# Two graph layers on eight cores: new instruction orders on four engines, new PSUM tenants, and two bias rows moved into the weight transfers

## The chip, the cores and the metric

The kernel runs on the 8 cores of one Trainium2 chip. Each core takes 8 of the 64 graphs and works alone; nothing is sent between cores. A core has five engines with a queue each, which work through their queues in order and wait for each other by semaphores: TensorE (PE in the profile; its weight loads are PEld), VectorE (DVE), ScalarE (ACT), GpSimd (POOL) and SyncE (SP), which here only starts transfers. Products land in PSUM, eight banks of 128 partitions by 512 floats (`bank[0]` to `bank[7]`). The time is the device time of the slowest core in microseconds (us), median of several runs.

## What is computed

For each of 64 graphs with 128 nodes and 128 features there are two layers with residuals. Cut to its core, and in float32:

```
h  = relu(layernorm(x));   a = (epsilon*I + adj) @ h                 # layer one
y  = a @ W1 + b1;          y = silu(y * rsqrt(mean(y^2) + 1e-6) * rms_weight)
x1 = x + y @ W2 + b2
h2 = relu(layernorm(x1))                                             # layer two
c  = relu(bn1(conv1(h2)))                                            # 1x1 convolution over features
xc = relu(bn2(conv2(c)) + h2)                                        # 17 taps over the nodes
s  = h2 @ w_se.T + b_se;   A = exp(-|s_i - s_j|^2);   m = relu(h2 @ w_msg.T + b_msg)
r, z, n = gates of a GRU cell with input [xc, A @ m] and state h2
out = x1 + (1 - z) * n + z * h2
```

The kernel multiplies exp by `adj_in` and not by a mask of ones, since the reference hands the adjacency to the second layer as its mask.

## The kernel before, in words

A core's 8 graphs are two groups `g` of four graphs (512 columns) and four pairs `a` of two graphs (256 columns). Layer one goes by pairs. Most of layer two goes by groups.

Layer one, for each pair: DVE takes the moments of x (`layernorm1`), POOL the inverse deviation and the shift (`layernorm1_scale`, L1215 to 1228), ACT applies them (`layernorm1_relu`), POOL adds epsilon to the diagonal of adj (`adjacency_eps`), PE multiplies (`aggregate`) and DVE copies the result (`aggregated`). The mean square of `a @ W1 + b1` is not taken from the 512 hidden features, but as a quadratic form: PE computes the Gram matrix of W1 once (`gram_matrix`, from the transfer `w1t`), ACT copies it (`gram_copy`), and then, for each pair, PE's `quadratic`, DVE's `quadratic`, PE's `mean_square`, DVE's `mean_square_eps`, POOL's `inverse_rms`, PE's `rms_rows` (which spreads the value over the partitions) and ACT's `inverse_rms_row` follow each other. `w1(a, c)` is the product with the c-th block of W1; blocks 2 and 3 go to the bank from which the row was read, so they wait for `rms_row_ready`. DVE's `v_of(a, c)` adds b1 and multiplies by the row, ACT's `silu_of` follows, PE's `w2(a, j)` is the second product for graph j of the pair, and DVE's `residual1` adds it to `x_b2`, which POOL made of x and b2 (`x_plus_b2`).

Layer two: `layernorm2` (DVE), `layernorm2_scale` (POOL), `layernorm2_relu` (ACT), and two transposes on PE (`h2_by_features`; `kept_by_features` for x1). Products in layer two whose errors matter run on float32r operands, split into a high and a low part: `exact` makes three products (L333, L334, L337: high by high weight, high by low weight, low by high weight). ACT makes the high parts of the weights (`split_high`), DVE the low ones (`split_low`, L946); the convolution also needs sums of neighbouring taps (`sum_taps`, L954, of which again a high and a low part is made). The 17 taps are computed on even and odd nodes apart, as three half convolutions p0, p1 and p2 of 9, 8 and 9 taps (`conv2_p0_tap(g, nth)` and so on). `seeds` gives s, `distance_operands` (four instructions on ACT) and `distances` the distances, `exponential` (ACT) and `masked` (DVE) the matrix, `messages`, `message_sum` and `message_relu` m, `gather` A @ m. The names `r_of_h2`, `z_of_nmp`, `n_of_xc` and so on are the three gates' products with h2, A @ m and xc. The tail of a group is `tanh_r_of`, `reset`, `n_input`, `tanh_n_of`, `h2_minus_n`, `tanh_z_of`, `z_part`, `output` and the transfer of the output.

`keep_warm(n)` multiplies zeros by ones, n times, into a bank that nobody reads: eight times before anything is there, then 3, 3 and 1 times in the opening, and four narrow ones before `h2_by_features(0)`.

What sets the order: each engine's queue is a list written out by hand, PE's at L553 to 723, ACT's at L834 to 904, DVE's at L1120 to 1216, POOL's at L1268 to 1290. A bank has many tenants in turn (the tables at L59 to 72); where the next tenant's own inputs don't imply that the last one has been read, PE's list holds a bare `pe.wait_ge(...)`. SP starts all loads at once, in the order of L308 to 324; the weights travel as lots of columns (`W_COLS`, `LOADS`, L31 to 43), each core's in one DRAM tensor. b2 and b_msg travel apart, as rows broadcast to 128 partitions:

```
load_weights("w2")
load_weights("layer1")
sp.dma_start(b2_sb[:], b2.partition_broadcast(P)).then_inc(b2_loaded, 16)
...
sp.dma_start(b_msg_sb[:], b_msg.partition_broadcast(P)).then_inc(b_msg_loaded, 16)
```

Of the kernel before, what the change touches and what calls it, by code (L numbers as in the profile page):

```python
# [12 lines left out]
P = 128  # L13
CORES = 8
GRAPHS = 64
PER = 4
# [4 lines left out]
HC = 4  # L21
TAPS = 17
# [8 lines left out]
W_COLS = {"w1t": HC * (P + 1), "w1": HC * P, "w2": HC * P, "msg": P, "conv1": P, "se": P, "hh": 3 * P, "conv2": TAPS * P,  # L31
          "ih": 6 * P, "tap_sums": (TAPS - 1) * P // 2}
W_AT = {}
for _name in W_COLS:
# [5 lines left out]
LOADS = {"w1t": (W_AT["w1t"], W_AT["w1"]), "w1": (W_AT["w1"], W_AT["w2"]), "w2": (W_AT["w2"], W_AT["msg"]),  # L40
         "layer1": (W_AT["msg"], W_AT["conv2"]), "conv2_a": (W_AT["conv2"], CONV2_MID), "conv2_b": (CONV2_MID, W_AT["ih"]),
# [29 lines left out]
IN_BANK = (4, 7)  # L71
GRAM_BANK, BIAS_BANK = 1, 0
# [6 lines left out]
def build(nc, lots, vectors, b_msg, b2, out):  # L79
    with ExitStack() as ctx:  # L80
# [10 lines left out]
        b_msg_sb = sb("b_msg_sb", [P, P])  # L91
        b2_sb = sb("b2_sb", [P, P])
# [78 lines left out]
        vec_loaded, b_msg_loaded, b2_loaded = sem("vec_loaded"), sem("b_msg_loaded"), sem("b2_loaded")  # L171
# [123 lines left out]
        def _(sp):  # L295
# [24 lines left out]
            sp.dma_start(b2_sb[:], b2.partition_broadcast(P)).then_inc(b2_loaded, 16)  # L320
# [3 lines left out]
            sp.dma_start(b_msg_sb[:], b_msg.partition_broadcast(P)).then_inc(b_msg_loaded, 16)  # L324
# [6 lines left out]
        def _(pe):  # L331
# [225 lines left out]
            keep_warm(3)  # L557
            gram_matrix()
            aggregate(0)
            keep_warm(3)  # L560
            quadratic(0)
            w1(0, 0)
            w1(0, 1)
            aggregate(1)
            keep_warm(1)
            mean_square(0)
            quadratic(1)
            w1(1, 0)
            aggregate(2)
            mean_square(1)  # L570
            rms_rows(0)
            w1(1, 1)
            quadratic(2)
            w1(0, 2)
            w1(0, 3)
            aggregate(3)
            mean_square(2)
            rms_rows(1)
            pe.wait_ge(b1_mean_sq_ready, 1)
            w1(2, 0)  # L580
            quadratic(3)
            w1(1, 2)
            w1(1, 3)
            rms_rows(2)
            pe.wait_ge(gram_ready, 1)
            w1(3, 0)
            mean_square(3)
            w1(3, 1)
            w1(2, 1)
            w2(0, 0)  # L590
            rms_rows(3)
            w2(0, 1)
            w2(1, 0)
            pe.wait_ge(x1_ready, 1)
            kept_by_features(0)
            w1(2, 2)
            w1(2, 3)
            w1(3, 2)
            w1(3, 3)
            w2(1, 1)  # L600
            keep_warm(4, conv1_ps(0))
            h2_by_features(0)
            kept_by_features(1)
            w2(2, 0)
            pe.wait_ge(x1_ready, 2)
            messages(0)
            w2(2, 1)
            conv1(0)
            h2_by_features(1)
            w2(3, 0)  # L610
            pe.wait_ge(x1_ready, 3)
            seeds(0)
            w2(3, 1)
            messages(1)
            pe.wait_ge(c1_ready, 1)
            kept_by_features(2)
            conv1(1)
            pe.wait_ge(kept_ready, 1)
            n_of_h2(0)
            h2_by_features(2)  # L620
            pe.wait_ge(x1_ready, 4)
            z_of_h2(0)
            pe.wait_ge(msg_sum_ready, 1)
            r_of_h2(0)
            seeds(1)
            pe.wait_ge(c1_ready, 2)
            conv2_p1_tap(0, 0)
            pe.wait_ge(gh_n_ready, 1)
            conv2_p0_tap(0, 0)
            conv2_p1_tap(0, 1)  # L630
            h2_by_features(3)
            conv2_p1_tap(0, 2)
            conv2_p0_tap(0, 1)
            conv1(2)
            conv2_p0_tap(0, 2)
            conv2_p1_tap(0, 3)
            conv2_p0_tap(0, 3)
            conv2_p1_tap(0, 4)
            conv2_p0_tap(0, 4)
            pe.wait_ge(dist_ops_ready, 1)  # L640
            distances(0)
            conv2_p0_tap(0, 5)
            conv2_p1_tap(0, 5)
            conv2_p0_tap(0, 6)
            conv1(3)
            pe.wait_ge(c1_ready, 3)
            n_of_h2(1)
            conv2_p1_tap(0, 6)
            pe.wait_ge(exp_ready, 1)
            seeds(2)  # L650
            conv2_p1_tap(0, 7)
            seeds(3)
            pe.wait_ge(c1_ready, 4)
            conv2_p1_tap(1, 0)
            conv2_p0_tap(0, 7)
            conv2_p1_tap(1, 1)
            conv2_p0_tap(0, 8)
            conv2_p1_tap(1, 2)
            pe.wait_ge(gh_n_ready, 2)
            conv2_p0_tap(1, 0)  # L660
            conv2_p2_tap(0, 0)
            conv2_p0_tap(1, 1)
            conv2_p2_tap(0, 1)
            conv2_p0_tap(1, 2)
            conv2_p2_tap(0, 2)
            conv2_p0_tap(1, 3)
            conv2_p2_tap(0, 3)
            conv2_p0_tap(1, 4)
            conv2_p2_tap(0, 4)
            conv2_p0_tap(1, 5)  # L670
            conv2_p2_tap(0, 5)
            conv2_p0_tap(1, 6)
            conv2_p2_tap(0, 6)
            conv2_p0_tap(1, 7)
            conv2_p2_tap(0, 7)
            conv2_p0_tap(1, 8)
            conv2_p2_tap(0, 8)
            conv2_p2_tap(1, 0)
            conv2_p1_tap(1, 3)
            conv2_p2_tap(1, 1)  # L680
            pe.wait_ge(p1_ready, 1)
            distances(1)
            conv2_p2_tap(1, 2)
            pe.wait_ge(dist_ops_ready, 2)
            messages(2)
            conv2_p2_tap(1, 3)
            messages(3)
            conv2_p2_tap(1, 4)
            conv2_p1_tap(1, 4)
            pe.wait_ge(conv_sum_ready, 1)  # L690
            gather(0)
# [4 lines left out]
            conv2_p1_tap(1, 7)  # L696
            conv2_p2_tap(1, 7)
            r_of_nmp(0)
            conv2_p2_tap(1, 8)
            r_of_xc(0)  # L700
            pe.wait_ge(exp_ready, 2)
            n_of_nmp(0)
            pe.wait_ge(msg_sum_ready, 2)
            gather(1)
            n_of_xc(0)
            pe.wait_ge(nmp_lo_ready, 1)
            r_of_h2(1)
# [12 lines left out]
            kept_by_features(3)  # L720
# [5 lines left out]
        def _(act):  # L726
# [121 lines left out]
            silu_of(0, 2)
            silu_of(0, 3)
# [39 lines left out]
            p1_scaled(0)
            distance_operands(1)  # L890
            exponential(1)
            conv2_high(0)
            message_relu(1)
            gathered_high(0)
            p1_scaled(1)
            tanh_r_of(0)
            gathered_high(1)
            conv2_high(1)
            tanh_n_of(0)
            tanh_z_of(0)  # L900
            tanh_r_of(1)
# [5 lines left out]
        def _(dve):  # L907
# [124 lines left out]
            def message_sum(g):  # L1032
                dve.wait_ge(b_msg_loaded, 16)
                dve.wait_ge(msg_done, 2 * g + 2)
                nc.vector.tensor_tensor(msg[:, g], by_graph(bank[MSG_BANK[g]][:]), b_msg_sb[:].unsqueeze(1).broadcast_to([P, PER, P]),
                                        ALU.add).then_inc(msg_sum_ready, 1)
# [84 lines left out]
            epsilon_identity()  # L1121
            bias_terms()
            layernorm1(1)
            derived_vectors()
            aggregated(0)
            layernorm1(2)
            layernorm1(3)
            gram_bias_of()
            quadratic(0)
            aggregated(1)  # L1130
            mean_square_eps(0)
# [222 lines left out]
```

## Time and profile before

| what | value |
|---|---|
| median of 3 runs | 83.24 us (82.59 to 83.43) |
| the profiled execution's own time | 83.16 us |
| its span on the slowest core (core 4) | 81.4 us |
| spans of the eight cores | 80.1 to 81.4 us |
| PE, DVE, ACT, POOL busy | 73.4, 52.5, 44.2, 21.7 us |
| moved by DMA | 4.50 MB |

The profile is of one execution. A span runs from a core's first instruction to its last; the execution's own time also holds what lies around it. Times in the rows count from the start of the core's span. Rows without a core are of core 4.

### The profile page before, as it was taken

How to read it: one execution, taken by the hardware profiler on the slowest of the kernel's cores; microseconds unless marked ns; L12 is line 12 of the kernel's file. 1: busy time of each engine (PE TensorE's matmuls, PEld its weight loads, DVE VectorE, ACT ScalarE, POOL GpSimd, SP SyncE). 2: the span in 40 equal slices, each digit the busy share in tenths (PEclk: the TensorE clock that was granted, in tenths of full speed). 3: DMA queues.
4: the chain of work that ended last, by engine and by line, in shares of the span. 5: the costliest groups of instructions: out<-in, count | busy, mean ns of one | idle time of the engine just before them, and what ended most of it. 6: DMA issues, size and time to landing. Idle time of an engine off the chain costs nothing.

```text
span 81.4 us, 1548 instructions; the slowest of 8 cores (80.1 to 81.4 us)
## 1 busy us (share of the span) xinstructions
PE 73.4 (90%) x480; PEld 66.1 (81%) x480; DVE 52.5 (64%) x159; ACT 44.2 (54%) x88; POOL 21.7 (27%) x39
## 2 busy tenths in 40 slices
PE   2996998999989699999999999999999999999900
PEld 2773986988879597889899998999999998788800
DVE  4750878499999999989760238200269407968980
ACT  4312144649937749695999999900023523554510
POOL 3074749632966060412320002500000052000000
PEclk9999999999999999999999999999999999999995
DMA  0979896991000000000000000000000000000303
GB/s 9 186 112 314 253 239 41 314 378 65 8 0 0 0 0 0 4 0 0 8 0 0 0 4 0 8 0 0 0 4 0 0 8 0 0 0 0 129 0 129
DMA packets 3032, 4.50 MB, mean 55 GB/s; under 512 B 464, under 2 KB 2000, under 8 KB 3024
## 3 DMA queue, kind: packets, MB, share of 16 engines
q1 hardware_dynamic: 2880, 4.39, 20.7%
q8 instruction: 4, 0.07, 0.4%
q10 hardware_dynamic: 144, 0.01, 0.1%
q14 instruction: 4, 0.03, 0.1%
HBM read 3.88 MB, written 0.52 MB: 54 GB/s over the span
## 4 chain that ended last, share of the span: by engine, by line
PE 64%; DVE 14%; DMA 7%; issue 6%; ACT 3%; DVEq 1%; SPq 1%
PE bank L333 13%; PE bank L337 12%; PE bank L334 12%; DMA w_raw<-lots 7%; PE bank L408 5%; PE bank L399 4%; DVE w_lo L946 3%; PE bank L359 3%; PE bank L447 2%; PE bank L454 2%; PE bank L462 2%; DVE v L997 2%; PE bank L416 2%; PE bank L372 2%; PE bank L423 1%
## 5 line engine op out<-in xcount | busy, mean ns | idle before, releaser
L333 PE MATMUL bank<-c_hi,w_hi 128*128 128x248 f32 (+3 forms) x52 | 15.3, 294 | 0.0
L337 PE MATMUL bank<-c_lo,w_hi 128*128 128x248 f32 (+3 forms) x52 | 14.8, 284 | 0.0
L334 PE MATMUL bank<-c_hi,w_lo 128*128 128x248 f32 (+3 forms) x52 | 14.8, 284 | 0.0
L333 PEld LDWEIGHTS bank<-c_hi,w_hi 128*128 128x128 f32 x52 | 9.8, 189 | 0.3 <-issue 0.2
L1222 POOL TENSOR_TENSOR rstd<-var,minus_half 128x2 f32<-128x2 f32 x8 | 6.1, 764 | 14.7 <-DVE var L965 11.5
L334 PEld LDWEIGHTS bank<-c_hi,w_lo 128*128 128x128 f32 x52 | 9.8, 189 | 0.1
L337 PEld LDWEIGHTS bank<-c_lo,w_hi 128*128 128x128 f32 x52 | 9.8, 189 | 0.0
L750 ACT ACTIVATE v<-v,vec 128x256 f32<-128x256 f32 x16 | 7.4, 501 | 4.1 <-DVE v L997 4.1
L345 PE MATMUL bank<-warm_x,warm_w 128*128 128x512 f32 (+1 forms) x19 | 7.9, 558 | 1.6 <-DVE warm_w L1109 1.6
L399 PE MATMUL bank<-agg,w_raw 128*128 128x256 f32 x32 | 8.5, 382 | 0.0
L408 PE MATMUL bank<-w_raw,v 128*128 128x128 f32 x64 | 8.3, 275 | 0.0
L408 PEld LDWEIGHTS bank<-w_raw,v 128*128 128x128 f32 x64 | 7.9, 192 | 0.1
L1259 POOL TENSOR_TENSOR mix_even<-h,p 128x256 f32<-128x256 f32 x2 | 1.5, 764 | 23.3 <-ACT p L798 23.3
L1052 DVE SCALAR_TENSOR_TENSOR even_part<-bank,bn_scale,mix_even 128x256 f32<-128x256 f32 x2 | 1.0, 484 | 9.8 <-PE bank L337 7.2
L997 DVE SCALAR_TENSOR_TENSOR v<-bank,vec,rms_row 128x256 f32<-128x256 f32 x16 | 6.9, 473 | 0.0
L345 PEld LDWEIGHTS bank<-warm_x,warm_w 128*128 128x128 f32 x19 | 5.0, 292 | 2.4 <-DVE warm_w L1109 1.6
L946 DVE TENSOR_TENSOR w_lo<-w_raw,w_hi 128x544 fp32r<-128x544 f32 (+3 forms) x8 | 6.6, 839 | 0.0
L740 ACT ACTIVATE h<-x_in,shift,rstd 128x128 f32<-128x128 f32 x8 | 3.5, 485 | 5.3 <-POOL shift L1225 3.4
L399 PEld LDWEIGHTS bank<-agg,w_raw 128*128 128x128 f32 x32 | 5.7, 190 | 0.6
L794 ACT ACTIVATE kernel_a<-bank 128x512 f32<-128x512 f32 x2 | 1.2, 598 | 7.8 <-PE bank L454 7.8
L729 ACT CAST w_hi<-w_raw 128x1088 fp32r<-128x1088 f32 (+3 forms) x5 | 4.7, 954 | 0.9 <-DVE w_raw L954 0.9
L333 PE MATMUL bank<-h_hi,w_hi 128*128 128x256 f32 (+1 forms) x15 | 5.1, 341 | 0.0
(123 smaller groups left out, 170.6 us busy)
## 6 DMA issues: line engine op xcount, KB each, us to landing
w_raw<-lots SPq DMA_DIRECT2D x2, 544.0 KB, 10.4
w_raw<-lots SPq DMA_DIRECT2D x2, 384.0 KB, 9.2
x_in<-lots SPq DMA_DIRECT2D x4, 128.0 KB, 5.8
adj_in<-lots SPq DMA_DIRECT2D x4, 128.0 KB, 5.6
w_raw<-lots SPq DMA_DIRECT2D x2, 256.0 KB, 6.0
w_raw<-lots SPq DMA_DIRECT2D x1, 258.0 KB, 6.1
out<-tanh_z SPq DMA_DIRECT2D x1, 256.0 KB, 2.0
out<-tanh_z SPq DMA_DIRECT2D x2, 128.0 KB, 1.8
```

The costliest lines, as they stand in the source:

```text
L333: nc.tensor.matmul(out_ps, part(w_hi, name, block_), hi, start=first, stop=False)
L334: nc.tensor.matmul(out_ps, part(w_lo, name, block_), hi, start=False, stop=False)
L337: return nc.tensor.matmul(out_ps, part(w_hi, name, block_), lo, start=False, stop=last)
L345: nc.tensor.matmul(ps, warm_w[:], warm_x[:, 0:ps.shape[1]], start=True, stop=True)
L399: nc.tensor.matmul(hidden_ps(a, c), raw("w1", c), agg[:, a], start=True, stop=True).then_inc(w1_done[a], 1)
L408: last = nc.tensor.matmul(w2_ps(a)[:, graph(j)], v[:, a % 2, c, graph(j)], raw("w2", c), start=c == 0, stop=c == HC - 1)
L729: nc.scalar.copy(w_hi[:, split_cols(lot)], w_raw[:, SPLITS[lot]]).then_inc(hi_ready[lot], 1)
L740: nc.scalar.activation(h1[:, a % 2, j], x_in[:, a, j], ACT.Relu, bias=shift1[:, a, j:j + 1], scale=rstd1[:, a, j:j + 1]).then_inc(h1_ready, 1)
L750: nc.scalar.activation(v[:, a % 2, c], v[:, a % 2, c], ACT.Silu, scale=col(f"rms_{c}")).then_inc(silu_ready[a], 1)
L946: nc.vector.tensor_tensor(w_lo[:, at:at + n], w_raw[:, raw_at:raw_at + n], w_hi[:, at:at + n].bitcast(F32), ALU.subtract).then_inc(lo_read ...
L997: nc.vector.scalar_tensor_tensor(v[:, a % 2, c], hidden_ps(a, c), col(f"b1_{c}"), rms_row[:, a], ALU.add, ALU.mult).then_inc(v_ready[a], 1)
L1222: nc.gpsimd.tensor_tensor(rstd[:, a], var[:, a], minus_half[:], ALU.pow).then_inc(rstd_ready, 1)
```

## The change

What is computed stays, and so do the instructions, apart from six warm products and two transfers.

- b2 and b_msg become 128 columns each (the row repeated on all partitions) of the lots `w2` and `layer1`. The two broadcast transfers, their tensors and their semaphores go; `x_plus_b2` waits for `raw_ready["w2"]`, `message_sum` for `raw_ready["layer1"]`.
- The tables of bank tenants are new, and with them the bare waits in PE's list.
- POOL's scale and shift of a layernorm are two functions now, called one after the other everywhere.
- All four lists are new. In PE's the warm products become 8, 2, 1 and 2.
- DVE makes the sums of taps and most low parts later: those of conv2_b, tap_sums and ih, and the second half of conv2_a's, come behind the last `w1`.

```
-W_COLS = {"w1t": HC * (P + 1), "w1": HC * P, "w2": HC * P, "msg": P, "conv1": P, ...
+W_COLS = {"w1t": HC * (P + 1), "w1": HC * P, "b2": P, "w2": HC * P, "b_msg": P, "msg": P, "conv1": P, ...
...
-FIRST_BANK = (3, 5, 0, 1)
-SECOND_BANK = (2, 4, 6, 7)
-KEPT_BANK = (3, 2)
-SEED_BANK = (0, 0)
-MSG_BANK = (5, 0)
-DIST_BANK = (0, 4)
-NMP_BANK = (3, 0)
-P1_BANK = (4, 7)
-P0_P2_BANK = (3, 6)
-R_BANK = (5, 3)
-Z_BANK = (1, 5, 6)
-HN_BANK = (3, 6)
-IN_BANK = (4, 7)
-GRAM_BANK, BIAS_BANK = 1, 0
+FIRST_BANK = (3, 7, 2, 1)
+SECOND_BANK = (0, 6, 5, 4)
+KEPT_BANK = (3, 1)
+SEED_BANK = (7, 3)
+MSG_BANK = (2, 7)
+DIST_BANK = (5, 7)
+NMP_BANK = (4, 7)
+P1_BANK = (0, 3)
+P0_P2_BANK = (1, 2)
+R_BANK = (0, 7)
+Z_BANK = (6, 6, 4)
+HN_BANK = (2, 0)
+IN_BANK = (3, 5)
+GRAM_BANK, BIAS_BANK = 4, 5
...
-            sp.dma_start(b2_sb[:], b2.partition_broadcast(P)).then_inc(b2_loaded, 16)
-            sp.dma_start(b_msg_sb[:], b_msg.partition_broadcast(P)).then_inc(b_msg_loaded, 16)
...
-                dve.wait_ge(b_msg_loaded, 16)
+                dve.wait_ge(raw_ready["layer1"], 16)
...
-                pool.wait_ge(b2_loaded, 16)
+                pool.wait_ge(raw_ready["w2"], 16)
```

The new lists, several calls to a line ("wait x n" is `pe.wait_ge(x, n)`). PE, after `keep_warm(8)`:

```
bias_squares() keep_warm(2) aggregate(0) gram_matrix() keep_warm(1) quadratic(0) keep_warm(2) mean_square(0)
w1(0,0) aggregate(1) w1(0,1) rms_rows(0) w1(1,0) quadratic(1) w1(0,2) w1(0,3) mean_square(1)
wait b1_mean_sq_ready 1, aggregate(2) w1(1,1) wait gram_ready 1, aggregate(3) quadratic(2) w1(2,0) rms_rows(1)
quadratic(3) mean_square(2) w1(1,2) w1(1,3) w1(2,1) mean_square(3) w2(0,0) rms_rows(2) w2(0,1) w1(2,2) w1(2,3)
w2(1,0) rms_rows(3) w2(1,1) w1(3,0) w1(3,1) w1(3,2) w1(3,3)
h2_by_features(0) w2(2,0) wait x1_ready 1, kept_by_features(0) w2(2,1) h2_by_features(1) kept_by_features(1)
wait x1_ready 2, seeds(0) wait x1_ready 3, messages(0) conv1(0) messages(1) conv1(1) w2(3,0) seeds(1) w2(3,1)
wait c1_ready 2, z_of_h2(0) h2_by_features(2) wait msg_sum_ready 1, n_of_h2(0)
wait x1_ready 4, p0(0,0) wait c1_ready 1, p1(0,0) p0(0,1) p1(0,1) p0(0,2) p1(0,2) p0(0,3) p1(0,3) p0(0,4)
h2_by_features(3) p0(0,5) p1(0,4) p0(0,6) p1(0,5) conv1(2) p1(0,6) p0(0,7) p1(0,7) p0(0,8)
wait dist_ops_ready 1, messages(2) wait kept_ready 1, seeds(2) conv1(3) messages(3) seeds(3)
p2(0,0) wait c1_ready 3, distances(0) p2(0,1) wait gh_n_ready 1, p0(1,0) p2(0,2) p0(1,1) p2(0,3) p0(1,2) p2(0,4) p0(1,3)
wait dist_ops_ready 2, p1(1,0) p0(1,4) p2(0,5) p0(1,5) p2(0,6) p0(1,6) p2(0,7) p0(1,7) p2(0,8) p1(1,1) p0(1,8)
wait msg_sum_ready 2, distances(1) p2(1,0) p1(1,2) p2(1,1) p1(1,3) wait c1_ready 4, gather(0) p2(1,2)
wait p1_ready 1, r_of_h2(0) p2(1,3) p1(1,4) wait exp_ready 2, gather(1) p2(1,4) p1(1,5) p2(1,5) p1(1,6) p2(1,6) p1(1,7)
r_of_nmp(0) p2(1,7) r_of_xc(0) p2(1,8) wait nmp_lo_ready 2, r_of_h2(1) wait conv_sum_ready 1, kept_by_features(2)
wait p1_ready 2, n_of_nmp(0) z_of_nmp(0) n_of_xc(0) r_of_nmp(1) z_of_xc(0) wait tanh_r_ready 1, n_of_h2(1) r_of_xc(1)
wait exp_ready 1, n_of_nmp(1) kept_by_features(3) n_of_xc(1) wait tanh_z_ready 1, z_of_h2(1)
wait nmp_lo_ready 1, z_of_h2(2) z_of_nmp(1) z_of_nmp(2) z_of_xc(1) z_of_xc(2)
```

DVE:

```
layernorm1(0) epsilon_identity() aggregated(0) layernorm1(1) gram_bias_of() bias_terms() quadratic(0) mean_square_eps(0)
layernorm1(2) aggregated(1) layernorm1(3) quadratic(1) v_of(0,0..2) mean_square_eps(1) aggregated(2) v_of(0,3)
aggregated(3) quadratic(2) split_low(layer1) quadratic(3) mean_square_eps(2) v_of(1,0..3) derived_vectors()
mean_square_eps(3) split_low(conv2_a,0) residual1(0) v_of(2,0) v_of(2,1) layernorm2(0) v_of(2,2) v_of(2,3) residual1(1)
layernorm2(1) v_of(3,0) split_low(conv2_a,1) h2_low(0) v_of(3,1) residual1(2) v_of(3,2) v_of(3,3) h2_low(1)
layernorm2(2) message_sum(0) split_low(conv2_b,1) split_low(conv2_b,0) residual1(3) conv1_low(1) conv1_low(0)
conv1_sum(0) layernorm2(3) conv1_sum_high(0) sum_taps() conv1_sum_low(0) kept_of(0) h2_low(2) h2_low(3)
split_low(tap_sums,0) conv1_low(2) split_low(tap_sums,1) conv1_low(3) conv1_sum(1) message_sum(1) conv1_sum_high(1)
masked(0) even_products(0) conv1_sum_low(1) masked(1) odd_columns(0) gathered_low(0) even_columns(0) conv2_relu(0)
split_low(ih) gathered_low(1) conv2_low(0) even_products(1) odd_columns(1) reset(0) even_columns(1) conv2_relu(1)
n_input(0) conv2_low(1) h2_minus_n(0) z_part(0) output(0) reset(1) n_input(1) kept_of(1) h2_minus_n(1) ...
```

ACT, up to the gates (POOL's list is nearly as before, with `inverse_rms(0)` behind `adjacency_eps(1)`, and `layernorm2_scale(0)` and `(1)` ahead of `x_plus_b2(3)`):

```
layernorm1_relu(0) gram_copy() layernorm1_relu(1) inverse_rms_row(0) layernorm1_relu(2) layernorm1_relu(3) silu_of(0,0)
split_high(layer1) silu_of(0,1) silu_of(0,2) inverse_rms_row(1) silu_of(0,3) split_high(conv2_a) silu_of(1,0..3)
inverse_rms_row(2) split_high(conv2_b) silu_of(2,0) inverse_rms_row(3) silu_of(2,1) silu_of(2,2) layernorm2_relu(0)
silu_of(2,3) h2_high(0) h2_full(0) layernorm2_relu(1) silu_of(3,0) silu_of(3,1) h2_high(1) h2_full(1) silu_of(3,2)
silu_of(3,3) conv1_high(0) conv1_high(1) conv1_full(0) conv1_full(1) layernorm2_relu(2) h2_high(2) distance_operands(0)
layernorm2_relu(3) h2_full(2) n_of_h2(0) h2_high(3) split_high(tap_sums) h2_full(3) conv1_high(2) message_relu(0)
conv1_full(2) conv1_high(3) conv1_full(3) distance_operands(1) p1_scaled(0) split_high(ih) exponential(0) exponential(1) ...
```

## Rows read from the trace of the kernel before

**Rows 1.** Spans and mean granted TensorE clock, two of eight cores

```profile
core 0: 80.5 us, clock 1.000
...
core 4: 81.4 us, clock 0.988
```

**Rows 2.** The page: busy time by engine, and low parts among the costliest groups

```profile
PE 73.4 (90%) x480; PEld 66.1 (81%) x480; DVE 52.5 (64%) x159; ACT 44.2 (54%) x88; POOL 21.7 (27%) x39
...
L946 DVE TENSOR_TENSOR w_lo<-w_raw,w_hi 128x544 fp32r<-128x544 f32 (+3 forms) x8 | 6.6, 839 | 0.0
```

**Rows 3.** PE's timeline: start, us, line, operation, count, idle before (0 to 32 us)

```profile
7.76 2.09 PE L359 MATMUL bank<-w_raw 128*128 128x129 f32 x8 [0.67 <-DMA w_raw<-lots]
...
10.35 1.35 PE L345 MATMUL bank<-warm_x,warm_w 128*128 128x512 f32 x3
11.54 0.59 PE L378 MATMUL bank<-agg,gram 128*128 128x256 f32 x2
...
27.27 0.41 PE L423 MATMUL bank<-eye,x 128*128 128x128 f32 x2 [0.63 <-DVE x L1003]
```

**Rows 4.** The chain that ended last: start, us, engine, line, count

```profile
15.07 0.43 PE bank L399 x2
...
15.94 0.37 PE bank L384 x4
16.31 0.27 PE bank L391 x2
...
17.45 0.88 PE bank L399 x4
...
30.30 0.47 PE bank L345 x4
...
36.30 0.12 PE bank L333
...
36.65 0.89 PE bank L408 x8
37.54 0.45 PE bank L447 x4
```

**Rows 5.** Busy time of the engines in stretches of core 4, granted clock, DMA

```profile
18.00:20.00 2.00, 2.00 (x15) 1.65 (x14) 2.00 (x7) 2.00 (x5) 0.21 (x2) 1.00 0.29 105
...
40.00:50.00 10.00, 9.98 (x78) 9.50 (x76) 3.97 (x10) 9.75 (x20) 1.04 (x2) 1.00 0.00 1
50.00:60.00 10.00, 10.00 (x83) 10.00 (x84) 2.71 (x7) 2.70 (x5) 1.66 (x2) 1.00 0.01 2
```

**Rows 6.** Timelines of DVE and PE at the end

```profile
75.39 0.68 DVE L1081 SCALAR_TENSOR_TENSOR tanh_r<-tanh_r,bank 128x512 f32<-128x512 f32 x1
...
76.88 0.28 PE L337 MATMUL bank<-xc_lo,w_hi 128*128 128x256 f32 x1
```

**Rows 7.** Timelines of ACT and DVE in the opening

```profile
5.77 0.88 ACT L740 ACTIVATE h<-x_in,shift,rstd 128x128 f32<-128x128 f32 x2 [3.11 <-POOL shift L1225]
...
10.80 0.42 DVE L978 COPY agg<-bank 128x256 f32<-128x256 f32 x1 [0.43 <-PE bank L372]
```

**Rows 8.** Timelines of POOL and DVE, 19 to 27 us

```profile
19.82 1.10 POOL L1235 TENSOR_TENSOR rms<-mean_sq,minus_half 128x2 f32<-128x2 f32 x1 [1.79 <-DVE mean_sq L990]
...
23.60 0.70 POOL L1235 TENSOR_TENSOR rms<-mean_sq,minus_half 128x2 f32<-128x2 f32 x1 [0.79 <-DVE mean_sq L990]
...
25.02 1.77 DVE L954 TENSOR_TENSOR w_raw<-w_raw 128x1024 f32<-128x1024 f32 x1
```

**Rows 9.** ACT's timeline: first and last of the second distance operations

```profile
50.10 0.66 ACT L787 ACTIVATE dist_l<-bank,vec 32x512 f32<-32x512 f32 x1
...
52.05 0.68 ACT L790 ACTIVATE dist_r<-bank,vec 32x512 f32<-32x512 f32 x1
```

**Rows 10.** DMA in a stretch of core 4: us, granted clock, share of the queues, GB/s

```profile
17.00:18.00 1.00, 1.00 1.03 404
```

**Rows 11.** PE's timeline on core 0, the Gram products

```profile
7.04 1.16 PE L359 MATMUL bank<-w_raw 128*128 128x129 f32 x8 [0.43 <-DMA w_raw<-lots]
```

More of the change, by code:

```diff
@@ L569, in _ @@
[L569 to L573, printed above, removed]
             w1(0, 2)
             w1(0, 3)
+            mean_square(1)
+            pe.wait_ge(b1_mean_sq_ready, 1)
+            aggregate(2)
+            w1(1, 1)
+            pe.wait_ge(gram_ready, 1)
             aggregate(3)
+            quadratic(2)
+            w1(2, 0)
+            rms_rows(1)
+            quadratic(3)
             mean_square(2)
-            rms_rows(1)
@@ L605, in _ @@
             pe.wait_ge(x1_ready, 2)
+            seeds(0)
+            pe.wait_ge(x1_ready, 3)
             messages(0)
-            w2(2, 1)
             conv1(0)
-            h2_by_features(1)
+            messages(1)
+            conv1(1)
             w2(3, 0)
-            pe.wait_ge(x1_ready, 3)
-            seeds(0)
+            seeds(1)
             w2(3, 1)
-            messages(1)
-            pe.wait_ge(c1_ready, 1)
-            kept_by_features(2)
-            conv1(1)
-            pe.wait_ge(kept_ready, 1)
@@ L619, in _ @@
[L619 to L623, printed above, removed]
-            r_of_h2(0)
[L625 to L683, printed above, removed]
@@ L684, in _ @@
-            pe.wait_ge(dist_ops_ready, 2)
-            messages(2)
+            pe.wait_ge(c1_ready, 2)
+            z_of_h2(0)
+            h2_by_features(2)
+            pe.wait_ge(msg_sum_ready, 1)
+            n_of_h2(0)
+            pe.wait_ge(x1_ready, 4)
+            conv2_p0_tap(0, 0)
+            pe.wait_ge(c1_ready, 1)
+            conv2_p1_tap(0, 0)
+            conv2_p0_tap(0, 1)
+            conv2_p1_tap(0, 1)
+            conv2_p0_tap(0, 2)
+            conv2_p1_tap(0, 2)
+            conv2_p0_tap(0, 3)
@@ new lines, in _ @@
+            conv2_p1_tap(0, 3)
+            conv2_p0_tap(0, 4)
+            h2_by_features(3)
+            conv2_p0_tap(0, 5)
+            conv2_p1_tap(0, 4)
+            conv2_p0_tap(0, 6)
+            conv2_p1_tap(0, 5)
+            conv1(2)
+            conv2_p1_tap(0, 6)
+            conv2_p0_tap(0, 7)
+            conv2_p1_tap(0, 7)
+            conv2_p0_tap(0, 8)
+            pe.wait_ge(dist_ops_ready, 1)
+            messages(2)
+            pe.wait_ge(kept_ready, 1)
+            seeds(2)
@@ new lines, in _ @@
+            conv1(3)
+            messages(3)
+            seeds(3)
+            conv2_p2_tap(0, 0)
+            pe.wait_ge(c1_ready, 3)
+            distances(0)
+            conv2_p2_tap(0, 1)
+            pe.wait_ge(gh_n_ready, 1)
+            conv2_p0_tap(1, 0)
+            conv2_p2_tap(0, 2)
+            conv2_p0_tap(1, 1)
+            conv2_p2_tap(0, 3)
+            conv2_p0_tap(1, 2)
+            conv2_p2_tap(0, 4)
+            conv2_p0_tap(1, 3)
+            pe.wait_ge(dist_ops_ready, 2)
```

306 lines of the change are left out of this document (168 added, 138 removed).

## The prediction

> **What bounds the kernel now.** I read the spans of the cores first. The slowest, core 4, is 0.9 us longer than core 0 [rows 1], and it sets the time. The page's first section shows TensorE (PE) busy for nine tenths of the span, with no other engine near it [rows 2]. An average hides stages, so I went through PE's timeline and the chain of waits. The reader should see three parts.
>
> (a) The opening, to 17.45 us: PE waits for w1t, computes the Gram matrix, fills time with warm products, and reaches the first quadratic at 11.54 [rows 3]. Its first two products that need the inverse RMS row, w1(0,2) and w1(0,3), run at 17.45 [rows 4].
>
> (b) 17.45 to 37.54, the rest of layer one. VectorE (DVE) has no free moment in it, 2.00 of 2.00 us in the stretch shown [rows 5], since it also makes the weights' low parts. PE waits for DVE and ScalarE (ACT) and has four warm products of 0.47 us together [rows 4]. The last w2 half ends at 36.65 + 0.89 = 37.54 [rows 4].
>
> (c) From 37.54 to 77.0 (76.88 and the last step of 0.12) PE is dense: 9.98 and 10.00 of 10 us in two stretches, where DVE is busy for only 3.97 and 2.71 [rows 4 to 6]. So DVE's work is piled up in (b), where it delays PE, and thin in (c).
>
> The run of this profile took 83.16 us, 1.76 over its span of 81.4; the median of the runs is 83.24, so the sum below stands for it to 0.1 us.
>
> **What the change does, step by step** (core 4; each time of the new order is my estimate, made by walking the new queues with the durations of before).
>
> Opening. aggregate(0) moves ahead of gram_matrix. Its inputs are there at 6.65 (h1: 5.77 + 0.88) [rows 7], a microsecond before w1t, so it fills idle time. Its copy no longer stands behind derived_vectors on DVE, where it started only at 10.80 [rows 7]. The Gram matrix stays at 7.76 to 9.84 [rows 3], its copy on ACT follows, one warm product of 0.40 covers that copy, and quadratic(0) starts at about 10.3. It takes 0.86 if the array still runs at its lower rate; DVE's product of 256 columns (0.4, as its copy [rows 7]) and the mean square follow, to about 12.2. An addition on DVE and 0.70 on GpSimd (POOL) [rows 8] give the inverse RMS at 13.2. Now w1(1,0) waits for the copy of agg(1), which stands behind layernorm1(2) on DVE: about 13.8. With quadratic(1), 2 x 0.43, w1(0,2) starts at about 14.75 against 17.45, 2.7 earlier. But aggregate(2), mean_square(1), w1(1,1) and quadratic(2) then still lie ahead, three at 0.43 (an aggregate streams as many columns as a w1) and 0.37 [rows 4]: 1.7. Net: 1.0.
>
> Rest of layer one. From w1(0,2) to w1(3,3) the new queue holds 13 w1, 2 aggregates and 2 quadratics (17 x 0.43 = 7.3), 3 mean squares (1.1), 3 row transposes of 0.27 (0.8), and 4 halves of w2 at 0.89 (3.6): 12.8 us [rows 4], to about 27.6. For each product that waits I looked for its input on the other engines and found it there first: rms_row(2) about 0.3 us ahead, the others more. The reason is that DVE makes only two of the eight low-part pieces of L946 ahead of this point; the others and sum_taps come later.
> Then 4 h2 and kept transposes of 0.27 at most, 4 halves of w2, 2 conv1 and 2 seeds (3 steps of 0.12 each) and 2 messages of 0.45 [rows 4], 7.0 us and a little for starts: the last w2 ends at about 34.7, against 37.54. There the new queue is also ahead by messages(1), conv1(1) and seeds(1), 0.45 + 0.36 + 0.36 = 1.2. Gain so far: 2.8 + 1.2 = 4.0. The gaps cross-check it: 1.0 of the opening, 0.47 of warm products, 0.63 of waiting before 27.27 [rows 3], which leaves some 1.9 for the shorter waits of (b).
>
> Layer two. The same products in another order, so 4.0 stays unless PE starts to wait. The tight places by my walk: (i) h2_by_features(3), behind ACT's four distance operations (50.10 to 52.73, 2.63 us [rows 9]) and layernorm2_relu(3): ready some 0.3 ahead; (ii) conv2_p1(1,0), which waits for the second distance operations: 0.2 ahead; (iii) p2(1,0), behind exponential(0) with its table load on ACT and masked(0) and even_products(0) on DVE: 0.5 ahead. An error of up to 0.6 at each costs 0 to 1.8 in all, since whatever stands behind a waiting product on PE waits too; below nothing is excluded, for (c) has no gap to close. I take 0.5, nearer to nothing, because DVE has 6.0 + 7.3 free microseconds in two stretches of (c) [rows 5] for what moves there: three pieces of low parts at a mean of 0.84 [rows 2] and sum_taps, 1.77 [rows 8]. The low part of tap_sums is ready about 0.9 before p2(0,0), that of ih 1.7 before r_of_nmp(0). Gain: 3.5.
>
> Beside DVE's instructions with two inputs in SBUF POOL is slow: inverse_rms took 1.10 beside a low part and 0.70 otherwise [rows 8]. In the new order sum_taps lies beside the scale and shift of layernorm2(3), which feed (i); that is up to 0.6 of the 1.8 and no extra term. The Trainium skill (SBUF — State Buffer, "Who interferes with whom") says that of two such instructions the later one is blocked for the whole length of the earlier. By that rule the shift would wait for all of sum_taps, h2_by_features(3) would be 0.6 late, and the sum would be 79.8 with that charge in place of my 0.5; the 0.4 that inverse_rms lost agrees with it in kind.
>
> Columns of lots. w2 and layer1 grow by 64 KB each, 0.16 us each at 404 GB/s [rows 10], hidden because w2 is first used near 21 and layer1's split starts near 17; without the cover it is 0.3. Of the two broadcasts that go nobody waited for: 0. The new bank tenants add waits on PE (c1_ready before z_of_h2(0), x1_ready before messages(0) and the first tap, msg_sum_ready, kept_ready, tanh_z_ready before z_of_h2(1)), with PE's whole queue behind each; by my walk each is met 0.4 us or more ahead, so 0, and an error falls under the 1.8. Scale and shift, now two steps on POOL, stay adjacent: 0.
>
> Tail. n_input(1), where the chain leaves PE for the last time, starts at 75.39, 6.0 before the end [rows 6]. The products behind n_of_xc(1) are nearly the same, so the tail moves with PE: 0.
> Sum: 83.16 - 4.0 + 0.5 = **79.7 us**.
>
> **Rivals.**
> R1, DVE takes over: conv2_b's low parts now stand ahead of residual1(3), sum_taps ahead of h2_low(2), and (i) to (iii) fail with more behind them. For: by my walk DVE is nearly full from 20 to 46. Against: its 13 free microseconds. It costs the 1.8 and a little more: half the gain, 83.16 - 2.0 = 81.2.
> R2, nothing: PE is the bound, its products are only permuted, and gaps of the same size come back elsewhere: 83.2. For: the nine tenths. Against: the waits named above have a known cause, which goes.
> R3, slower: the array's rate. Of 19 warm products six go, and products that ran at the higher rate may run at the lower one. The granted clock reads 1.00, the 2.4 GHz level, in every stretch shown, but core 4's Gram products took 2.09 where core 0's took 1.16 [rows 3, 11], and its three warm ones behind them still 0.40 apiece: core 4 worked at half rate until about 11.5, after PE had stood idle before the Gram matrix. Each microsecond of full-rate work done at half rate costs one more. It decides from 3.5 us of such work, seven of time, beyond 11.5: the kernel is slower than before if the rate rises only after 18.5. At 20.5 it gives 83.16 + 1.0 = 84.2. Against: aggregate(0) now lies in that idle time. The Trainium skill (TensorE: Matmul & The Clock Gate, Part 1) says that the slow clock is the default and that activity releases it; by that rule alone, taking warm products out leads to this rival, and the two cores' rows agree that the rate is not fixed.
> The other way, if the slowest core then works like core 0, its 0.9 [rows 1] goes too: 78.8.
>
> **How the numbers follow.** A measurement tells about 1% (0.8 us) from no change. Forecast (78.4 to 80.6): 0.67; R1 (80.6 to 82.3): 0.18; R2: 0.09; R3: 0.06. The first two are faster by over 1% (0.85), R2 is within 1% (0.09), R3 slower (0.06). The low end is 83.16 - 4.0 - 0.9 = 78.3, or 78.4; the high end takes in most of R1, 81.9.
>
> **What would show it.** Right: on core 4 the first quadratic near 10.3, w1(0,2) near 14.8, w1(3,3) ending near 27.6, the last w2 near 34.7, PE's end near 73.5, no idle PE above 0.3 us after 15, DVE busy for more than 4 us in each ten from 40 to 60. Wrong: idle PE ahead of transposes or taps with DVE as the releaser (R1); w1(3,3) ending as late as before (R2); w1 products at 0.86 instead of 0.43 after 12 us (R3).

## The result, and the profile after

The changed kernel takes **78.66 us** (median of 4 runs, 78.42 to 79.99) beside 82.91 for the kernel before in the same runs; the ratio is 0.9473, with a 95% interval of 0.9392 to 0.9553. Measured a second time, beside two of its variants, it took 78.41 us beside 82.82, ratio 0.9465 (0.9414 to 0.9517). The forecast was 79.7, within 78.4 to 81.9. In some executions of every kernel one core or two lie some 1 to 5 us behind the others, and the ratios leave out the executions that are over 1.5% above the fastest of their kernel.

The profiled execution took 78.42 us, the slowest span is 76.6, and the page is that of core 7. The spans first, beside [rows 1]:

```profile
core 0: 76.2 us, clock 0.989
...
core 2: 75.9 us, clock 1.000
...
core 4: 76.5 us, clock 0.991
...
core 7: 76.6 us, clock 0.990
```

All eight lie within 0.7 us, and no core stands out as core 4 did before. The page's busy times, and the shares of the chain that ended last:

```profile
PE 70.1 (92%) x474; PEld 63.2 (83%) x474; DVE 51.7 (67%) x159; ACT 45.1 (59%) x88; POOL 21.2 (28%) x39
...
PE 86%; DVE 7%; issue 2%; ACT 1%; DVEq 1%
```

PE is busy for less time than in [rows 2] (six warm products are gone, and from the Gram products on nothing runs at half rate), but for more of the span. The same summary of the chain for the kernel before:

```profile
PE 64%; DVE 14%; DMA 7%; issue 6%; ACT 3%; DVEq 1%; SPq 1%
```

The path that sets the end lay on DVE for twice as long. Not all of PE's 86% is a gain: on core 7 the first microseconds of the chain are warm products, while on core 5, with the same span, they are the transfer of w1t, and its chain reads 78% PE, 7% DMA and 6% DVE. PE's timeline on core 7 (start, us, line, operation, count, idle before), beside [rows 3]:

```profile
7.37 1.16 PE L355 MATMUL bank<-w_raw 128*128 128x129 f32 x8
...
8.89 0.70 PE L374 MATMUL bank<-agg,gram 128*128 128x256 f32 x2
...
13.05 0.67 PE L395 MATMUL bank<-agg,w_raw 128*128 128x256 f32 x2 [0.58 <-DVE agg L973]
...
39.00 0.38 PE L412 MATMUL bank<-eye,h_nodes 128*128 128x128 f32 x2
```

The Gram products take 1.16 us, the full rate, where core 4's took 2.09, and aggregate(0), now ahead of them, leaves no idle time before them on this core. The first quadratic starts at 8.89. The row at 13.05 is w1(1,0), which waits for its copy on DVE. PE waits three times for another engine on this core, at 1.60, 13.05 and 10.26:

```profile
PE bank L341 <- DVE warm_w L1104: 1.6, 1, 1.6
PE bank L395 <- DVE agg L973: 0.6, 1, 0.6
PE bank L380 <- DVE quad L980: 0.2, 1, 0.2
```

After 13.05 the profile shows no wait of PE for another engine. From the chain of waits of core 7 (start, us, what), beside [rows 4, 6]:

```profile
14.15 0.86 PE bank L395 x4
...
25.41 1.73 PE bank L395 x8
...
33.30 0.89 PE bank L404 x8
...
70.59 0.70 DVE tanh_r L1076
```

These are w1(0,2) and w1(0,3) at 14.15, the last four w1 products, which end at 27.14, the last half of w2, which ends at 34.19, and n_input(1) at 70.59. Last the stretches of core 7 (us, busy time of PE, PEld, DVE, ACT, POOL with counts, granted clock, DMA share, GB/s), beside [rows 5]:

```profile
30.00:40.00 10.00, 10.00 (x81) 9.67 (x81) 8.92 (x27) 9.21 (x21) 2.48 (x4) 1.00 0.01 2
40.00:50.00 10.00, 10.00 (x85) 9.86 (x85) 3.62 (x8) 7.85 (x15) 0.78 (x2) 1.00 0.01 2
50.00:60.00 10.00, 10.00 (x85) 9.86 (x84) 5.45 (x10) 4.58 (x7) 0.69 (x1) 1.00 0.00 1
```

PE is full already from 30, and DVE's load is spread: 8.92, 3.62 and 5.45.

### The profile page after: what moved, and what is told of

Read it like the earlier page. It is cut to its first block, busy times and chain, and to the rows that moved or that the text cites. A ratio compares the mean times of both kernels' runs of the same rounds, so it can differ in the third digit from the quotient of the medians.

```text
span 76.6 us, 1533 instructions; the slowest of 8 cores (75.9 to 76.6 us)
## 1 busy us (share of the span) xinstructions
PE 70.1 (92%) x474; PEld 63.2 (83%) x474; DVE 51.7 (67%) x159; ACT 45.1 (59%) x88; POOL 21.2 (28%) x39
## 4 chain that ended last, share of the span: by engine, by line
PE 86%; DVE 7%; issue 2%; ACT 1%; DVEq 1%
PE bank L329 14%; PE bank L333 14%; PE bank L330 14%; PE bank L404 9%; PE bank L395 8%; PE bank L341 6%; PE bank L374 3%; PE bank L450 2%; PE bank L458 2%; PE bank L443 2%; PE bank L368 2%; PE bank L380 2%; PE bank L412 1%; PE bank L355 1%; PE bank L419 1%
## 5 line engine op out<-in xcount | busy, mean ns | idle before, releaser
L341 PE MATMUL bank<-warm_x,warm_w 128*128 128x512 f32 x13 | 6.3, 619 | 1.6 <-DVE warm_w L1104 1.6
L941 DVE TENSOR_TENSOR w_lo<-w_raw,w_hi 128x544 fp32r<-128x544 f32 (+3 forms) x8 | 5.9, 750 | 0.0
L1037 DVE TENSOR_TENSOR kernel_a<-kernel_a,adj_in 128x512 f32<-128x512 f32 x2 | 1.4, 693 | 6.5 <-ACT kernel_a L789 6.5
L341 PEld LDWEIGHTS bank<-warm_x,warm_w 128*128 128x128 f32 x13 | 3.6, 295 | 2.2 <-DVE warm_w L1104 1.6
L1226 POOL TENSOR_TENSOR rstd<-var,minus_half 128x2 f32<-128x2 f32 x4 | 2.8, 702 | 8.8 <-DVE var L960 8.8
L330 PE MATMUL bank<-h_hi,w_lo 128*128 128x256 f32 (+1 forms) x15 | 4.8, 319 | 0.0
```

What stands on the lines that cost most here:

```text
L330: nc.tensor.matmul(out_ps, part(w_lo, name, block_), hi, start=False, stop=False)
L341: nc.tensor.matmul(ps, warm_w[:], warm_x[:, 0:ps.shape[1]], start=True, stop=True)
L941: nc.vector.tensor_tensor(w_lo[:, at:at + n], w_raw[:, raw_at:raw_at + n], w_hi[:, at:at + n].bitcast(F32), ALU.subtract).then_inc(lo_read ...
L1226: nc.gpsimd.tensor_tensor(rstd2[:, a], var2[:, a], minus_half[:], ALU.pow).then_inc(rstd2_ready, 1)
```

## The experiments

**1. DVE's late work alone, in the kernel before.** PE's list and the banks stay those of before; sum_taps and the low parts of tap_sums and ih move behind conv1_sum_high(0), and their high parts on ACT move with them.

```
             v_of(1, 3)
-            sum_taps()
             residual1(0)
...
             conv1_sum_high(0)
+            sum_taps()
             conv1_sum_low(0)
             h2_low(2)
+            split_low("tap_sums", 0, 2)
...
             even_columns(0)
+            split_low("ih")
```

> The kernel before, PE's order untouched, with only VectorE's sum_taps and the low parts of tap_sums and ih moved to layer two (and ScalarE's high parts of them). Theory (they stood ahead of residual1(0), residual1(1) and layernorm2): the idle 0.63 to 0.8 us before the first kept transpose goes and the waits before the h2 transposes shrink, 82.9 - 1.2 to 1.9 = 81.0 to 81.7. Rival (the gain needs PE's new order, since other inputs come as late): 82.9, within 0.4.

Measured: 82.79 us, ratio 1.0026 (0.9998 to 1.0054). In the time the rival held: no difference. The trace shows that this is a gain and a loss. PE's timeline on core 0 of that run:

```profile
25.39 0.38 PE L423 MATMUL bank<-eye,x 128*128 128x128 f32 x2
...
34.20 1.05 PE L408 MATMUL bank<-w_raw,v 128*128 128x128 f32 x8
...
43.04 1.06 PE L454 MATMUL bank<-dist_r,dist_l 96*128 96x128 f32 x8
...
49.11 0.36 PE L333 MATMUL bank<-c_hi,w_hi 128*128 128x264 f32 x1 [0.55 <-DVE c_lo L1017]
```

and on core 3 of the kernel before, which starts its first product of w2 within 0.1 us of the same time:

```profile
26.26 0.41 PE L423 MATMUL bank<-eye,x 128*128 128x128 f32 x2 [0.63 <-DVE x L1003]
...
35.48 1.05 PE L408 MATMUL bank<-w_raw,v 128*128 128x128 f32 x8
...
44.32 1.06 PE L454 MATMUL bank<-dist_r,dist_l 96*128 96x128 f32 x8
...
48.97 0.36 PE L333 MATMUL bank<-c_hi,w_hi 128*128 128x264 f32 x1
```

The wait of 0.63 at the kept transpose is gone, and the last half of w2 and `distances(0)` start 1.28 earlier; the theory had 1.2 to 1.9 for the whole kernel. By 49 us nothing of it is left: the first tap of p1 of the second group waits for conv1's result, 0.55 here and 0.55 to 0.58 on every other core, and starts at 49.11, where the kernel before has 48.97. That result comes from ACT, behind the high part that was moved into its list (core 0):

```profile
42.61 1.05 ACT L729 CAST w_hi<-w_raw 128x1024 fp32r<-128x1024 f32 x1
```

In the kernel before ACT is busy for 9.75 of 10 us in this stretch [rows 5], so 1.05 us more in its queue are paid. In the kernel after the same high part lies at 40.10 on core 7, and PE waits for nothing behind it. That ACT's queue alone took the gain back is read from the trace; a run with the high part in another place was not made.

**2. The new orders, with DVE's work back in layer one.** Here PE's list, the banks and the opening are those of after; the second half of conv2_a, conv2_b, sum_taps, tap_sums and ih are split early again, most of them together ahead of residual1(0). The kernel before has three of these pieces further ahead, before v_of(1, 0).

```
             derived_vectors()
             mean_square_eps(3)
             split_low("conv2_a", 0, 2)
+            split_low("conv2_a", 1, 2)
+            split_low("conv2_b", 1, 2)
+            split_low("conv2_b", 0, 2)
+            sum_taps()
             residual1(0)
...
```

> The changed kernel, with the low parts and sums of the weights made early again: the second half of conv2_a, both halves of conv2_b and sum_taps directly behind the first half of conv2_a on VectorE, tap_sums behind layernorm2(0) and v_of(2,3), ih behind h2_low(0); ScalarE's high parts of ih and tap_sums early to match. Theory (VectorE's weights work in layer one was what PE waited for): some 3.7 us of it now stand ahead of residual1(0) to residual1(1), where VectorE has hardly a free moment, so the time goes from 78.6 to 80.5 to 82, with idle PE between 22 and 32 us and VectorE named as its releaser. Rival (PE's own order alone made the gain, and VectorE has room): 78.6, within 0.4.

Measured: 84.63 us, ratio 1.0231 (1.0185 to 1.0277): 6 us more than the kernel after, and slower than before. The direction was the theory's, the size was not. PE's and ACT's timelines on core 5 of that run, which lost least:

```profile
27.06 1.10 PE L395 MATMUL bank<-agg,w_raw 128*128 128x256 f32 x4 [1.60 <-ACT rms_row L740]
30.18 0.77 PE L412 MATMUL bank<-eye,h_nodes 128*128 128x128 f32 x2 [2.02 <-ACT h_nodes L751]
30.75 1.92 PE L404 MATMUL bank<-w_raw,v 128*128 128x128 f32 x8
...
33.92 0.57 PE L412 MATMUL bank<-eye,h_nodes 128*128 128x128 f32 x2
```

```profile
26.15 0.51 ACT L745 ACTIVATE v<-v,vec 128x256 f32<-128x256 f32 x1 [3.17 <-DVE v L992]
26.56 0.35 ACT L740 COPY rms_row<-bank 128x256 f32<-128x256 f32 x1
```

Two waits of 1.60 and 2.02 us stand behind DVE's load: the row for the first comes from ACT behind a silu, which waits 3.17 us for DVE. After them eight products of w2 take 1.92 us where the kernel after needs 1.05. The stretches of core 2 of that run, which has the same two waits, show the granted clock (the column before the last two):

```profile
28.00:30.00 2.00, 0.20 (x1) 0.00 (x0) 2.00 (x5) 1.13 (x4) 0.67 (x2) 0.79 0.00 0
30.00:32.00 2.00, 1.78 (x8) 1.67 (x9) 1.90 (x10) 1.50 (x5) 0.50 (x1) 0.50 0.00 0
...
34.00:36.00 2.00, 2.00 (x11) 2.00 (x11) 1.14 (x3) 1.65 (x6) 0.00 (x0) 0.50 0.01 4
```

PE was busy for 0.20 of 2 us, then the clock stood at 0.50 (the 1.2 GHz level) while PE had work again, on core 2 to 36 us. On core 5 it was back by 34. The Trainium skill (TensorE: Matmul & The Clock Gate, Part 1) says that the array falls back to half rate when it has been idle; these rows agree. That term was missing from the expectation.

**3. The same with the gaps filled.** Into the two gaps go 12 and 16 narrow products of zeros.

```
             w1(3, 1)
+            keep_warm(12, conv1_ps(0))
             w1(3, 2)
             w1(3, 3)
+            keep_warm(16, conv1_ps(0))
             h2_by_features(0)
```

> The kernel with the late weights moved back into layer one, and in its two gaps on PE (1.61 us before w1(3,2), 2.02 us before h2_by_features(0)) 12 and 16 narrow products of zeros into a half bank that nobody reads. The gaps themselves stay. Theory (the gaps cost 3.63 us, and the half rate behind them is a price of its own, 1.7 us): 84.63 - 1.7 = 82.9 us, granted clock 1.00 between 32 and 36 us, eight w2 products in about 1.05 us where they took 1.92. Rival (the lower clock has nothing to do with the gaps): 84.6 us.

Measured: 83.88 us, ratio 1.010 (1.0036 to 1.0164), by the ratios 1.1 us less than without the fillers (0.0131 x 82.8); the theory had 1.7. PE's timeline on its core 5:

```profile
30.82 0.62 PE L412 MATMUL bank<-eye,h_nodes 128*128 128x128 f32 x2
31.28 1.06 PE L404 MATMUL bank<-w_raw,v 128*128 128x128 f32 x8
...
34.50 0.62 PE L412 MATMUL bank<-eye,h_nodes 128*128 128x128 f32 x2 [1.04 <-ACT h_nodes L753]
```

The products are back at 1.06, and the granted clock reads 1.00 on all eight cores from 28 to 36 us, so the half rate came from the gaps. But h2_by_features(1) now waits 1.04: from h2_by_features(0) to it are 3.68 us, with the low clock 3.74. On this core the half rate was hidden behind the next operand of DVE and ACT. The 1.1 us come from cores like core 2, where the low clock lasted longer: its last half of w2 starts 1.15 behind core 5's (38.92 and 37.77), though both left h2_by_features(0) within 0.04. Of the 6 us about 5 are thus the load that was put back on DVE (with two high parts on ACT), and 1 the clock.

**4. The opening alone, put back.** In the kernel after, the Gram matrix goes ahead of aggregate(0) again, and on DVE bias_terms, layernorm1(1) and derived_vectors go ahead of the copy of aggregate(0).

```
             keep_warm(2)
-            aggregate(0)
             gram_matrix()
+            aggregate(0)
             keep_warm(1)
```

> The changed kernel with the opening's order undone: gram_matrix ahead of aggregate(0) on PE, and bias_terms, layernorm1(1) and derived_vectors ahead of the copy of agg(0) on VectorE. Theory (the opening is a chain and its first microsecond is worth 1.0 to 1.3): first quadratic about 1.2 later, time 79.6 to 79.9. Rival (PE is full later on, so the chain's start is hidden, or derived_vectors, which leaves the crowded stretch behind 20 us, gives it back): 78.6, within 0.4.

Measured: 79.77 us, ratio 0.9631 (0.9576 to 0.9687), 1.4 us more than the kernel after by the ratios (0.0166 x 82.8), as the theory had it. It has two parts. The middle core's span is 77.0 in the profiled execution, 0.8 more than after's 76.2. The rest is one core further behind, core 1 with 77.9, by its timeline of PE:

```profile
9.71 0.67 PE L374 MATMUL bank<-agg,gram 128*128 128x256 f32 x2 [1.57 <-DVE agg L973]
...
12.01 1.06 PE L368 MATMUL bank<-adj_eps,h 128*128 128x128 f32 x4
12.86 1.06 PE L395 MATMUL bank<-agg,w_raw 128*128 128x256 f32 x2
```

and by its stretch from 12 us:

```profile
12.00:14.00 2.00, 2.00 (x9) 1.70 (x8) 1.93 (x9) 0.00 (x0) 2.00 (x3) 0.50 0.98 309
```

After 1.57 us of waiting the granted clock fell to 0.50, and w1 took 1.06 where 0.60 is the full rate. The other seven cores wait 0.4 to 1.4 us there and keep 1.00. In the new opening no core waits more than 0.6, once its warm products have begun.

**5. The later warm products.** The kernel after without the five products behind bias_squares (2, 1 and 2).

```
             bias_squares()
-            keep_warm(2)
             aggregate(0)
             gram_matrix()
-            keep_warm(1)
             quadratic(0)
-            keep_warm(2)
```

> The changed kernel without the five warm products behind bias_squares (2, 1 and 2); the first eight stay. Theory (they lie in waits, and the rate follows real products from the aggregate on): 78.6, within 0.3. Rival R3 of the prediction (fewer warm products leave the array at half rate): PE's first products take twice as long until some time after 11, plus 0.5 to 2.

Measured: a median of 81.63 us (79.56 to 82.21), no ratio. In five of the six executions the last core ended 3 to 4 us behind the middle one, in the sixth (79.56) 1.8, and which cores were late changed from one to the next. Of the ten executions of the kernel after, two had their last core 1.7 behind the middle one, and the others at most 0.6. In the profiled one seven cores end between 75.7 and 77.8 and core 0 at 80.4; its timeline of PE:

```profile
8.02 2.09 PE L355 MATMUL bank<-w_raw 128*128 128x129 f32 x8 [0.55 <-DMA w_raw<-lots]
...
15.05 1.06 PE L395 MATMUL bank<-agg,w_raw 128*128 128x256 f32 x2
...
17.86 1.03 PE L395 MATMUL bank<-agg,w_raw 128*128 128x256 f32 x4
```

and its stretch from 14 us:

```profile
14.00:16.00 2.00, 2.00 (x8) 1.62 (x8) 1.73 (x7) 0.00 (x0) 1.92 (x4) 1.00 0.90 314
```

Core 0 worked at half rate to about 17.8 us, under a granted clock that reads 1.00, and core 1 of the same run at full rate from its Gram products on (1.06 us at 6.61). So my theory (worth nothing) fell and the rival's mechanism is real: without these products the rate rises at different times on different cores, and on some of them late.

**6. The four narrow warm products.** Taken out of the kernel before, and put into the kernel after, ahead of h2_by_features(0).

```
             w2(2, 1)
-            keep_warm(4, conv1_ps(0))
             h2_by_features(0)
```

> The kernel before without the four narrow warm products ahead of h2_by_features(0). Theory (they fill a wait there: ScalarE's h2 nodes of pair 0 were ready only 0.1 to 0.3 later): minus 0 to 0.2. Rival (they were paid in full): minus 0.47.

```
             w1(3, 3)
+            keep_warm(4, conv1_ps(0))
             h2_by_features(0)
```

> The changed kernel with the four narrow warm products of the kernel before put back, ahead of h2_by_features(0). Theory (PE is now without gaps there, so everything issued is paid): plus 0.36 to 0.47, 79.0. Rival (PE waits at h2_by_features(0) for ScalarE anyway, as it did before): plus 0 to 0.15.

Measured: 82.39 us, ratio 0.9981 (0.9961 to 1.0), and 79.14 us, ratio 0.95 (0.9448 to 0.9553; the kernel after has 0.9465). Neither is told apart from its parent. On the trace of core 0 the last half of w2 starts 18.41 us behind mean_square(1) in the kernel after, and 18.48 with the four products of 0.47: the transposes behind them are shorter by nearly as much. Before, they filled a wait: without them PE waits 0.32 there for ACT on core 0.

**7. b2 and b_msg as broadcasts again.**

```
+            sp.dma_start(b2_sb[:], b2.partition_broadcast(P)).then_inc(b2_loaded, 16)
...
-                pool.wait_ge(raw_ready["w2"], 16)
+                pool.wait_ge(b2_loaded, 16)
```

> The changed kernel with b2 and b_msg loaded apart again, as broadcast transfers in their old places, all orders kept. Theory (nobody waited for them, and the weights behind them are used late): 78.6, within 0.3. Rival (the broadcast's slow stretch holds up conv2_a's and conv2_b's transfers, which ScalarE's high parts now wait for): plus 0.5 to 1.5, with DMA named as a releaser on ScalarE.

Measured: 78.49 us, beside 78.41 for the kernel after, ratio 0.9549 (0.9483 to 0.9615). The intervals overlap: no difference shown.

**8. One order further, and the kernel after again.** The last wait on PE, 0.58 at 13.05, comes from DVE. DVE and POOL on core 7 of the kernel after, from the timeline of all engines:

```profile
11.84 0.72 POOL L1245 TENSOR_TENSOR adj_eps<-adj_in,eps_eye 128x256 f32<-128x256 f32 x1
11.88 0.71 DVE L961 TENSOR_SCALAR minus_mean<-moments 128x2 f32<-128x2 f32 x1
...
12.50 0.41 DVE L973 COPY agg<-bank 128x256 f32<-128x256 f32 x1
```

An instruction on two columns takes 0.71 us, because it starts just behind POOL's adjacency_eps(2) and ends with it. The experiment moves that behind layernorm1_shift(2).

```
-            adjacency_eps(2)
             layernorm1_scale(2)
             layernorm1_shift(2)
+            adjacency_eps(2)
```

> The changed kernel with GpSimd's adjacency_eps(2) behind the scale and shift of layernorm1(2). In the changed kernel every core's PE stands idle for 0.59 us before w1(1,0), for the copy of agg(1), which is late because VectorE's minus_mean of layernorm1(2) took 0.71 instead of 0.16 beside adjacency_eps(2). Theory (the two engines block each other, and this wait is the last gap of PE): minus_mean at 0.16, the gap nearly gone, 78.6 - 0.5 = 78.1. Rival (the next instruction of GpSimd, the scale, blocks it as long, or aggregate(2) becomes late and takes it back): 78.6, within 0.2.

> The kernel after, unchanged, with five rounds beside the others, as the measure for differences of less than one per cent: 78.4 to 78.9 us.

> The kernel after with POOL's adjacency_eps(2) behind layernorm1_shift(2), a second time, beside the kernel after itself. Theory (DVE's minus_mean, 0.71 us beside POOL's adjacency_eps and 0.16 us without it, holds the copy that w1(1,0) waits for, and PE is full from there to the end): 0.4 to 0.6 us less than the kernel after. Rival (the next late operand takes the place): no difference.

Measured: 77.96 us, ratio 0.9443 (0.9402 to 0.9484), and the second time 78.17, ratio 0.9453 (0.9393 to 0.9513), beside the kernel after with 78.41. From DVE's timeline, and from PE's, on core 5 of the first run:

```profile
11.91 0.16 DVE L961 TENSOR_SCALAR minus_mean<-moments 128x2 f32<-128x2 f32 x1
```

```profile
12.54 0.67 PE L395 MATMUL bank<-agg,w_raw 128*128 128x256 f32 x2
```

The instruction takes 0.16 and w1(1,0) starts at 12.54 with no wait. adjacency_eps(2) now runs at 13.00, and DVE's instruction on two columns that starts beside it there, layernorm1(3)'s at 13.11, takes 0.64; nothing on PE waits for that one. On the trace the wait is gone, and the middle core's span is 75.7 and 75.9 in the two profiles, 76.2 in the kernel after. In the time it shows as 0.24 us beside the kernel after, with intervals that overlap. It has the lowest times of all the versions; that it beats the kernel before is shown, that it beats the kernel after is not.

## Why the prediction was right, and where its sizes were off

The middle of the forecast was 1.0 us too high (79.7 against 78.66), its direction and its mechanism held. The two profiled executions give a larger gain than the medians: 4.8 between the slowest spans, 4.25 between the medians (82.91 to 78.66) and 4.3 between the middle cores (80.5 to 76.2); the forecast was 3.5. The slowest core before was core 4 with its half-rate opening, so about 0.5 of what follows is that core's. Step by step:

- **The last w2 half.** Forecast 2.8 earlier (37.54 to 34.7); measured 3.35 (34.19). With the 1.2 of products done ahead of it that makes 4.55, and PE's end did move by 4.55, from 77.0 to 72.45 (the last product at 72.33 and its step of 0.12). So layer two gave nothing back.
- **The opening** was mis-sized: I kept core 4's Gram products at half rate (7.76 to 9.84) and got the first quadratic at 10.3; they ran at full rate and it came at 8.89. Of these 1.4 us 0.6 are left at w1(0,2) (14.15, forecast 14.75), since w1(1,0) still waits 0.58 for its copy; w1(3,3) is 0.46 earlier than forecast, the last w2 0.51. The excess is all there by 14.15. I had named this case ("the other way", 78.8), and it is the one that came. Experiments 4 and 5 bear on the reason: the rate of the array in the first 18 us differs from core to core, and with fewer fillers, or with a longer wait, more cores are late.
- **The 0.5 for new waits in layer two** was not spent: PE waits for no engine after 13.05. The place that I thought tightest was close: POOL's shift took 0.56 beside sum_taps (0.20 at 13.29), as the rule of the Trainium skill (SBUF — State Buffer, "Who interferes with whom") has it, and ACT's relu behind it, from 38.09 for 0.88, ends at 38.97; h2_by_features(3) starts at 39.00.
- **The tail** moved by 4.8 (75.39 to 70.59), 0.25 more than PE's end; I had 0. In sum 0.55 of the opening, 0.5 not spent and 0.25 are the 1.3 between the forecast gain of 3.5 and the 4.8 by which the span fell.
- **DVE's load moved to layer two, but not where I looked.** "More than 4 us in each ten from 40 to 60" missed in the first of the two (3.62); the work lies between 30 and 40.
- **The cross-check by gaps** counted 0.47 for the four warm products. Experiment 6 shows that they cost the kernel before nothing measurable.
- **The reason.** I gave DVE's unloading as the cause. Experiments 1 and 2 bear it out for layer one: the unloading is worth 1.2 to 1.3 us there even in the old order, and without it the new order is slower than the kernel before (84.63, with the pieces where experiment 2 has them). But in the old order layer two gives the gain back (82.79). The prediction charged 0.5 for waits in layer two, and in the new order not even that was spent; it did not say that the gain hangs on where ACT's high parts lie. The new orders without the new opening give 79.77, with it 78.41. The opening's 1.4 and the unloading's 1.2 leave about 1.6 of the 4.25, by subtraction, to the rest of the new orders together. Which of PE's list, ACT's list and the banks keeps layer two from paying was not separated: no run has PE's new list with ACT's old one, or the new banks alone.

Of the rivals, R1 and R2 did not come. R3's mechanism exists and is held off in most executions by the five remaining fillers. The columns of lots cost nothing that shows (experiment 7), and no wait of PE after 13.05 shows a cost of the banks.

## What to carry to other kernels

An order of one engine is worth only what the orders of the others let through: make the queues together, and test each alone before calling one of them the cause. When such a test shows no difference, compare the traces step by step: it can be a gain and a loss of the same size. Filler products in an opening are judged on the slowest core and over several executions, since the middle core may not need them. When a short instruction in the trace is several times as long as its twins, look at what the neighbouring engine runs beside it, and move the one that nobody waits for.

## What the runs showed of the hardware

The half rate shows in two ways. In experiments 2 and 4 the granted clock itself reads 0.50 while products take twice as long; in experiment 5 the products of core 0 take twice as long in the first 18 us under a granted clock of 1.00, as core 4's did before (its stretch from 8 to 10 us reads 1.00 too). So in an opening the durations have to be read, not the clock column.

DVE's minus_mean took 0.71 us beside POOL's adjacency_eps, and 0.16 without it. The other way round, POOL's shift waits for the end of DVE's sum_taps on core 7 of the kernel after:

```profile
36.72 1.22 DVE L949 TENSOR_TENSOR w_raw<-w_raw 128x1024 f32<-128x1024 f32 x1
37.43 0.56 POOL L1231 TENSOR_TENSOR shift<-minus_mean,rstd 128x2 f32<-128x2 f32 x1
```

The Trainium skill (SBUF — State Buffer, "Who interferes with whom") says that whichever of the two engines starts first keeps the shared ports for its whole instruction; the rows agree, with the delay on DVE at 11.88 and on POOL's shift at 37.43.
